# A four-layer graph-attention kernel: unsplit early tiles, and fill-in work moved between tiles

## The chip, the cores and the metric

The kernel runs on one core of one Trainium2 chip. The metric is the device time of one execution in microseconds (us). TensorE is called PE, VectorE DVE, ScalarE ACT, GpSimd POOL and SyncE SP. PE multiplies 128x128 blocks into PSUM; the other engines read and write SBUF and PSUM; engines meet only at semaphores.

## What is computed

Four graph-attention layers in a row on N = 2048 nodes with 128 features, each with layer norm, relu and a residual, all over one 2048 x 2048 adjacency matrix:

```python
h = relu(layernorm(x))
x = x + gat8(h, adj)     # layer 0: 8 heads, elu, then a 1024 -> 128 projection and bias
x = x + gat(h', adj)     # layer 1: one head, gelu
x = x + gat(h'', adj)    # layer 2: one head, elu
x = x + gat(h''', adj)   # layer 3: one head, elu
# one head:
Wh = h @ W;  s1 = Wh @ a1;  s2 = Wh @ a2
e  = leaky_relu(s1[:, None] + s2[None, :], 0.2);  e = where(adj > 0, e, -big)
out = softmax(e, axis=1) @ Wh          # rows without neighbours get the mean of Wh
```

## The kernel before

**How the scores are made.** The exponential of a leaky relu is a maximum of two products. So the unnormalized attention is one DVE instruction per tile: `probs = min(max(rho, t), adjT)`, where rho depends on the destination node (a row spread over all partitions), t on the source node (one value per partition), and adjT is the adjacency, transposed, as 0 or 1. The remaining factor v goes into the stationary side's partner V, a [128 sources, 129] block whose last column gives the softmax denominator. PE then accumulates `probs^T @ V` over the 16 source tiles j. For the exponent's range both factors are shifted by the maximum of s2.

**Passes.** In layer n >= 1 (and in the last head of layer 0) the 16 blocks of destination nodes go in four passes p: p = 0 has 8 blocks (1024 columns), p = 1 has 5 (640), p = 2 two and p = 3 one. The scores of p = 2 and p = 3 are made together, 384 columns at once. `late_unit(n, p, asides)` is PE's loop over the 16 source tiles of a pass; `tiles(n, p, first, end)` makes their scores on DVE. Eight buffers go around, so DVE can be at most eight tiles ahead of PE (in the passes of 384 columns two tiles share a buffer). A dictionary `asides` puts other PE work of the next or the last layer behind source tile j: key (j, 0) means in the middle of the tile's matmuls, (j, 1) behind them.

**The seam between two layers.** The first 8 blocks of nodes of a layer are finished well before the others. Layers 1 and 3 (EARLY) use this: in `early_unit` PE does source tiles 0 to 7 of pass 0 with scores based on a maximum over the first half only; when the second half is known (`take_scores`, `spread_late_max`, `late_center`), ACT rescales the three accumulator banks (`rescale`), and `rest_of_first_pass` goes on with source tiles 8 to 15. Tiles 6 and 7, and 8 and 9, are done bank by bank, so that ACT can rescale one bank while PE fills another. Around it run: `transpose_rows`, `project_rows` (output projection of layer 0), `transpose_normed` (transposes normalized rows), `late_wh` (h @ W with s2, s1), `rows_of_s1` (L697, the s1 of the first half as rows, which ACT copies, SP stores to DRAM and loads spread over the partitions, for rho), `spread_early_max` (L728) and `spread_late_max` (L736), `late_s1` (L707, L712, s1 of the second half, spread by PE), `sum_raw` and `mean_rows` (L721, L519, the mean for rows without neighbours).

**What sets the order.** Each engine's order is written out by hand and nothing is reordered at run time. On DVE, `early_center` (L1805) waits for L728 behind tile 15 of layer 0's 384-column tiles; `add_to_x(1, 3, 0)` (L1707), which waits for `project_rows(3, 0)` (L658), stands between DVE's tiles 2 and 3 of layer 1; `take_scores(n, 2)` (L1789, L1791), which waits for `late_wh(n, 3, 0)` (L690), stands before tile 5, `late_center` (L1825) before tile 6 and `rescale_factors` before tile 7. In layer 3 ACT's `late_mean` makes from the mean the fill (L1283), shifts X (L1289), waits for DVE's `add_fill` (L1843), makes a second fill (L1086), and then evicts pass 0 with 16 instructions in two halves (L1112, L1115); DVE adds each half to X (L1700, L1714).

## Time and profile before

| | us |
|---|---|
| three runs | 748.60, 747.01, 747.28 |
| median | 747.28 |
| the profiled execution | 748.6 |
| its span, first to last instruction | 746.9 |
| PE busy in it | 736.6 |
| DVE busy in it | 625.3 |
| ACT busy in it | 338.2 |

The eight heads of layer 0 take the span up to about 505 us, layer 1 begins at about 543, layer 2 at 617, layer 3 at 680. A busy share says how long an engine had an instruction in flight; PE's matmuls overlap, each lasts longer than the time to the next one. A matmul in fp32 shows as two records, so a block of 128 destinations by one source tile counts 2.

### The profile page before, as it was taken

What the parts mean: (1) busy time and instruction counts of PE and PEld (TensorE: products, weight loads), DVE (VectorE), ACT (ScalarE), POOL (GpSimd) and SP (SyncE); (2) the same over time, 40 slices, a digit from 0 to 9 for tenths busy, and PEclk for the clock granted to TensorE, in tenths of its full rate; (3) what the DMA queues carried; (4) which work ended last, traced back from release to release, by engine and by line L of the source; (5) the groups of instructions that cost most, each with busy time, mean ns of one, the idle gap of its engine ahead of it and who ended that gap; (6) DMA issues with size and microseconds to landing.
All of it is one profiled execution on the core that took longest, in us unless ns stands there. A gap on an engine that the chain in (4) does not pass through costs nothing.

```text
span 746.9 us, 16160 instructions
## 1 busy us (share of the span) xinstructions
PE 736.6 (99%) x6492; PEld 730.3 (98%) x6492; DVE 625.3 (84%) x1067; ACT 338.2 (45%) x931; POOL 16.6 (2%) x38
## 2 busy tenths in 40 slices
PE   8999999999999999999999999999999999999998
PEld 8889999999999999999999999999999999998998
DVE  4999779797787979779796887968987969798878
ACT  4987541452543245244333613453444353644460
POOL 4000000000000000000000000000000000000000
PEclk9999999999999999999999999999999999999999
DMA  9992000000000000000000000000000000000001
GB/s 294 339 384 115 30 29 1 28 0 28 28 0 28 0 28 0 28 28 0 28 0 28 0 28 28 0 0 1 30 2 1 1 29 2 1 1 29 3 1 57
DMA packets 14371, 30.99 MB, mean 41 GB/s; under 512 B 1384, under 2 KB 7680, under 8 KB 14336
## 3 DMA queue, kind: packets, MB, share of 16 engines
q1 hardware_dynamic: 11648, 21.58, 8.2%
q0 software_dynamic: 2688, 8.92, 3.4%
q8 instruction: 24, 0.39, 0.2%
q14 instruction: 11, 0.09, 0.0%
HBM read 29.37 MB, written 1.13 MB: 41 GB/s over the span
## 4 chain that ended last, share of the span: by engine, by line
PE 89%; DVE 5%; ACT 3%; DMA 1%; issue 1%; SPq 0%; DVEq 0%
PE acc L544 56%; PE acc L633 15%; PE acc L570 7%; PE side L748 3%; PE side L488 3%; DVE probs L1610 2%; ACT adjT L908 1%; DVE probs L1608 1%; PE acc L690 1%; DMA W0t<-in_W_t_dram 1%; PE acc L467 1%; ACT V L941 1%; DMA rho<-s_dram 0%; PE side L707 0%; PE side L658 0%
## 5 line engine op out<-in xcount | busy, mean ns | idle before, releaser
L544 PE MATMUL acc<-V,probs 128*128 128x129 f32 x3840 | 436.8, 275 | 2.0 <-DVE probs L1508 1.5
L544 PEld LDWEIGHTS acc<-V,probs 128*128 128x128 f32 x3840 | 432.7, 192 | 2.9 <-DVE V L1452 1.6
L1516 DVE SCALAR_TENSOR_TENSOR probs<-rho,t_now,adjT 128x1024 f32<-128x1024 f32 x238 | 290.0, 1277 | 10.5 <-PE acc L544 8.5
L1610 DVE SCALAR_TENSOR_TENSOR probs<-rho,t_now,adjT 128x640 f32<-128x640 f32 (+4 forms) x163 | 127.9, 839 | 15.4 <-PE acc L570 8.8
L1009 ACT ACTIVATE hpT<-rows 32x256 f32<-32x256 f32 x224 | 92.8, 414 | 66.6 <-DVE rows L1553 64.2
L633 PE MATMUL acc<-V,probs 128*128 128x129 f32 x768 | 91.1, 276 | 0.6 <-DVE probs L1610 0.6
L633 PEld LDWEIGHTS acc<-V,probs 128*128 128x128 f32 x768 | 88.1, 192 | 1.4 <-DVE probs L1610 0.9
L994 ACT ACTIVATE fill<-mean_now,empty 128x128 f32<-128x128 f32 x120 | 36.7, 396 | 92.4 <-DVE den L1529 92.3
L1561 DVE TENSOR_TENSOR X<-X,side 128x512 f32<-128x512 f32 x28 | 19.3, 688 | 63.5 <-PE side L748 63.5
L570 PEld LDWEIGHTS acc<-stage,probs 128*128 128x128 f32 x512 | 58.7, 192 | 2.9 <-issue 2.2
L570 PE MATMUL acc<-stage,probs 128*128 128x129 f32 x512 | 60.4, 276 | 1.1 <-DVE probs L1608 0.9
L633 PE MATMUL acc<-stage,probs 128*128 128x129 f32 x512 | 59.1, 276 | 0.0
L633 PEld LDWEIGHTS acc<-stage,probs 128*128 128x128 f32 x512 | 58.3, 192 | 0.1
L972 ACT ACTIVATE V<-v_now 128x4 f32<-128x4 f32 x28 | 5.9, 209 | 79.8 <-PE side L488 79.8
L974 ACT ACTIVATE V<-side,vy_now 128x128 f32<-128x128 f32 x112 | 31.5, 364 | 0.0
L1538 DVE SCALAR_TENSOR_TENSOR rows<-acc,den,fill 128x128 f32<-128x128 f32 x112 | 30.8, 343 | 0.3
L488 PE MATMUL side<-W,hT 128*128 x224 | 29.6, 275 | 0.0
L748 PE MATMUL side<-Wout,hpT 128*128 x224 | 27.3, 275 | 0.0
L488 PEld LDWEIGHTS side<-W,hT 128*128 128x128 f32 x224 | 27.3, 192 | 0.0
L748 PEld LDWEIGHTS side<-Wout,hpT 128*128 128x128 f32 x224 | 26.1, 192 | 0.0
L908 ACT ACTIVATE adjT<-stage 128x1024 bf16<-128x1024 int32 x24 | 23.9, 1045 | 0.4 <-DMA stage<-in_adj_t_dram 0.4
L1001 ACT ACTIVATE rows<-rows 128x512 f32<-128x512 f32 x28 | 17.5, 630 | 10.3 <-DVE rows L1538 10.2
(234 smaller groups left out, 464.4 us busy)
## 6 DMA issues: line engine op xcount, KB each, us to landing
stage<-in_adj_t_dram SPq DMA_DIRECT2D x24, 512.0 KB, 8.1
rho<-rho_dram POOLq DMA_DIRECT2D x15, 512.0 KB, 3.9
hpT<-in_adj_t_dram SPq DMA_DIRECT2D x4, 512.0 KB, 8.5
xn<-in_adj_t_dram SPq DMA_DIRECT2D x4, 512.0 KB, 9.1
rho<-s_dram SPq DMA_DIRECT2D x3, 512.0 KB, 3.6
X<-in_x_dram SPq DMA_DIRECT2D x2, 512.0 KB, 4.5
W0t<-in_W_t_dram SPq DMA_DIRECT2D x1, 512.0 KB, 5.2
W<-in_L_gnn_W_heads_dram SPq DMA_DIRECT2D x1, 512.0 KB, 6.5
```

The lines of the kernel that those rows point to most:

```text
L488: last = nc.tensor.matmul(side[:, g % 2, k * D:(k + 1) * D], hT[:, j * P:(j + 1) * P], w, start=True, stop=True)
L544: last = nc.tensor.matmul(group(c, k), probs[:, j % RING, k * P:(k + 1) * P], V[:, j, :], start=(j == 0 and k % PER_BANK == 0), stop=(j == ...
L570: last = nc.tensor.matmul(late_group(0, k), slot_of(n, 0, j)[:, k * P:(k + 1) * P], V_of[n % 2][:, j, :], start=(j == 0 and opens_bank(0, ...
L633: last = nc.tensor.matmul(late_group(c, k), slot_of(n, p, j)[:, i * P:(i + 1) * P], v[:, j, :], start=(j == 0 and opens_bank(c, k)), stop= ...
L748: last = nc.tensor.matmul(side[:, b, k * D:(k + 1) * D], hpT[:, 4 * b + k, :], w, start=True, stop=True)
L908: nc.scalar.activation(adjT[:, j, c * CH:(c + 1) * CH], landing(n), ACT.Sign).then_inc(adj_ready, 1)
L974: last = nc.scalar.activation(V[:, 4 * g + k, 0:D], side[:, g % 2, k * D:(k + 1) * D], ACT.Copy, scale=vy_now[:, 4 * g + k:4 * g + k + 1])
L994: ins = nc.scalar.activation(fill[:, k, :], mean_now[:, :], ACT.Copy, scale=empty[:, c, k:k + 1])
L1009: last = nc.scalar.activation(hpT[b:b + Q, :, a:a + Q], rows[a:a + Q, 1, :, b:b + Q], ACT.Copy)
L1516: nc.vector.scalar_tensor_tensor(probs[:, j % RING, :], rho[:, c * CH:(c + 1) * CH], t_now[:, j:j + 1], adjT[:, j, c * CH:(c + 1) * CH], A ...
L1538: ins = nc.vector.scalar_tensor_tensor(rows[:, 0, k, :], group(c, k)[:, 0:D], den[:, 3, k:k + 1], fill[:, k, :], ALU.mult, ALU.add)
L1610: return nc.vector.scalar_tensor_tensor(slot_of(n, p, j)[:, first:end], rho[:, at + first:at + end], t_now[:, j:j + 1], adjT[:, j, at + fi ...
```

## The change

Four things, on PE, ACT and DVE:

- `early_unit` no longer splits a tile into halves; asides stand only behind whole tiles, and several are one tile later or in another order, in both early layers.
- `late_s1` goes from before the rescaled banks to behind tiles 10 and 11; ACT's `late_rho(n, 3)` and `(n, 2)` go behind its scaling of V. In layer 3 `sum_raw` goes from behind tile 10 to behind tile 14, and `mean_rows` from behind tile 14 of pass 0 to behind tile 1 of pass 1.
- In the pass before layers 1 and 3, `rows_of_s1` and (layer 0) `spread_early_max` are later, and `project_rows(1, 1)` earlier.
- DVE's order changes with it in three places of layer 3.

```diff
             def early_unit(n, asides):
                 for j in range(NK - 2):
-                    for half, ks in enumerate((range(0, NK // 2), range(NK // 2, NK))):
-                        early_tile(n, j, ks)
-                        if (j, half) in asides:
-                            asides[(j, half)]()
+                    early_tile(n, j, range(NK))
+                    if j in asides:
+                        asides[j]()
...
             def rest_of_first_pass(n, asides):
-                late_s1(n, 3)
-                late_s1(n, 2)
                 for b, ks in enumerate(banks_of()):
...
                 early_unit(1, {
-                    (0, 1): lambda: (transpose_normed(1, 1, 0, x_written, chunk_no(1, 1, 0)),
-                                     transpose_normed(1, 1, 1, x_written, chunk_no(1, 1, 1))),
-                    (1, 0): lambda: transpose_rows(3, 0, hT_ready, chunk_no(1, 1, 0)),
-                    (1, 1): lambda: (late_wh(1, 1, 0), project_rows(3, 0), late_wh(1, 1, 1),
-                                     transpose_normed(1, 2, 0, x_written, chunk_no(1, 2, 0))),
-                    (2, 1): lambda: (late_wh(1, 2, 0), transpose_normed(1, 3, 0, x_written, chunk_no(1, 3, 0))),
-                    (3, 0): lambda: late_wh(1, 3, 0),
-                    (4, 0): lambda: spread_late_max(1)})
+                    0: lambda: (transpose_normed(1, 1, 0, x_written, chunk_no(1, 1, 0)),
+                                transpose_normed(1, 1, 1, x_written, chunk_no(1, 1, 1))),
+                    1: lambda: (late_wh(1, 1, 0), transpose_rows(3, 0, hT_ready, chunk_no(1, 1, 0)), late_wh(1, 1, 1),
+                                transpose_normed(1, 2, 0, x_written, chunk_no(1, 2, 0))),
+                    2: lambda: (project_rows(3, 0), late_wh(1, 2, 0)),
+                    3: lambda: transpose_normed(1, 3, 0, x_written, chunk_no(1, 3, 0)),
+                    4: lambda: (late_wh(1, 3, 0), spread_late_max(1))})
...
                 early_unit(3, {
-                    (0, 1): lambda: (transpose_normed(3, 1, 1, hT_ready, chunk_no(3, 0, 1)), late_wh(3, 1, 0)),
-                    (1, 1): lambda: (late_wh(3, 1, 1), transpose_normed(3, 2, 0, x_written, chunk_no(3, 2, 0)),
-                                     transpose_normed(3, 3, 0, x_written, chunk_no(3, 3, 0))),
-                    (2, 1): lambda: (late_wh(3, 2, 0), late_wh(3, 3, 0)),
-                    (3, 1): lambda: spread_late_max(3)})
+                    0: lambda: (transpose_normed(3, 1, 1, hT_ready, chunk_no(3, 0, 1)), late_wh(3, 1, 0)),
+                    1: lambda: (late_wh(3, 1, 1), transpose_normed(3, 2, 0, x_written, chunk_no(3, 2, 0))),
+                    2: lambda: (late_wh(3, 2, 0), transpose_normed(3, 3, 0, x_written, chunk_no(3, 3, 0))),
+                    3: lambda: late_wh(3, 3, 0),
+                    4: lambda: spread_late_max(3)})
...
                              (9, 0): lambda: project_rows(1, 0),
-                             (11, 1): lambda: project_rows(1, 1),
-                             (10, 0): lambda: (rows_of_s1(1), spread_early_max(1))})
+                             (10, 1): lambda: project_rows(1, 1),
+                             (11, 1): lambda: rows_of_s1(1),
+                             (13, 1): lambda: spread_early_max(1)})
...
-                    rest_of_first_pass(1, {})
+                    rest_of_first_pass(1, {10: lambda: late_s1(1, 3), 11: lambda: late_s1(1, 2)})
...
-                    rest_of_first_pass(3, {10: lambda: sum_raw(3),
-                                           14: lambda: mean_rows(3, WL[:, 2, 0:D], 1, late_rho_ready, 12)})
+                    rest_of_first_pass(3, {10: lambda: late_s1(3, 3), 11: lambda: late_s1(3, 2), 14: lambda: sum_raw(3)})
...
-                        late_unit(n, 2, {(0, 1): half[1], (4, 0): half[2], (6, 0): half[3], (9, 1): lambda: rows_of_s1(m),
+                        late_unit(n, 2, {(0, 1): half[1], (4, 0): half[2], (6, 0): half[3], (10, 1): lambda: rows_of_s1(m),
...
-                    late_unit(3, 1, {})
+                    late_unit(3, 1, {(1, 1): lambda: mean_rows(3, WL[:, 2, 0:D], 1, late_rho_ready, 12)})
...
                 rescale(n, 1)
                 rescale(n, 2)
+                scale_late_v(n, 12, 16)
+                nc.scalar.activation(v[:, 0:NK, :], v[:, 0:NK, :], ACT.Copy, scale=shift[:, 1:2]).then_inc(v_rescaled, 1)
                 late_rho(n, 3)
                 late_rho(n, 2)
-                scale_late_v(n, 12, 16)
-                nc.scalar.activation(v[:, 0:NK, :], v[:, 0:NK, :], ACT.Copy, scale=shift[:, 1:2]).then_inc(v_rescaled, 1)
...
-                    tiles(n, 1, 0, 4)
+                    tiles(n, 1, 0, 6)
                     if n > 1:
                         mean(n, n)
-                    tiles(n, 1, 4, 8)
+                    tiles(n, 1, 6, 8)
...
-                    tiles(3, 0, 2, 4)
+                    tiles(3, 0, 2, 3)
                     take_scores(3, 1)
                     late_scale(3, 2)
-                    tiles(3, 0, 4, 5)
+                    tiles(3, 0, 3, 5)
                 else:
+                    tiles(3, 1, 8, 10)
                     mean_elu(3)
-                    tiles(3, 1, 8, 11)
+                    tiles(3, 1, 10, 13)
                     add_fill(3)
-                    tiles(3, 1, 11, 16)
-                    for i in range(2):
-                        add_linear(4, 0, i)
-                        add_to_x(4, 0, i)
+                    add_linear(4, 0, 0)
+                    add_to_x(4, 0, 0)
+                    tiles(3, 1, 13, 14)
+                    add_linear(4, 0, 1)
+                    add_to_x(4, 0, 1)
+                    tiles(3, 1, 14, 16)
                     tiles(3, 2, 0, 9)
```

## Rows read from the trace of the kernel before

**Rows 1.** The page: busy time of each engine, and TensorE's granted clock in 40 slices.
```profile
PE 736.6 (99%) x6492; PEld 730.3 (98%) x6492; DVE 625.3 (84%) x1067; ACT 338.2 (45%) x931; POOL 16.6 (2%) x38
...
PEclk9999999999999999999999999999999999999999
```

**Rows 2.** Windows: stretch, its length, busy of PE, PEld, DVE, ACT, POOL, clock, DMA.
```profile
11.40:14.80 3.40, 3.40 (x18) 3.40 (x16) 1.81 (x5) 2.84 (x5) 1.82 (x3) 0.50 1.03 358
```

**Rows 3.** Waits of PE: line waited for, us in total, times, longest.
```profile
PE acc L570 <- DVE probs L1608: 0.9, 3, 0.4
PE acc L633 <- DVE probs L1610: 0.6, 2, 0.3
```

**Rows 4.** Timeline before layer 1: start, us, what, count, [idle before <- releaser].
```profile
535.50 0.27 PE L697 MATMUL acc<-ident,s_cols 128*8 128x128 f32 x1
...
536.03 0.29 DVE L1805 TENSOR_REDUCE neg_e<-acc 128x1 f32<-128x128 f32 x1
...
540.08 0.42 ACT L1093 ACTIVATE rows<-rows 128x256 f32<-128x256 f32 x1 [0.35 <-DVE rows L1673]
...
540.66 1.33 ACT L1215 ACTIVATE rho_wide<-rho,neg_e 128x512 f32<-128x512 f32 x2 [0.17 <-DMA rho<-s_dram]
...
542.14 1.28 DVE L1608 SCALAR_TENSOR_TENSOR probs<-rho_wide,t_early,adjT 128x1024 f32<-128x1024 f32 x1 [0.25 <-ACT rho_wide L1215]
```

**Rows 5.** Timeline of layer 1's early half, tiles 1 to 7.
```profile
548.99 0.39 PE L658 MATMUL side<-Wout,hpT 128*128 128x128 f32 x2
...
549.41 0.29 DVE L1707 TENSOR_TENSOR X<-X,side 128x128 f32<-128x128 f32 x1 [0.82 <-PE side L658]
...
550.48 1.28 DVE L1608 SCALAR_TENSOR_TENSOR probs<-rho_wide,t_early,adjT 128x1024 f32<-128x1024 f32 x1
...
552.22 1.06 PE L570 MATMUL acc<-stage,probs 128*128 128x129 f32 x8
...
553.11 0.39 PE L690 MATMUL acc<-WL,hT 128*128 128x130 f32 x2
...
553.89 1.28 DVE L1608 SCALAR_TENSOR_TENSOR probs<-rho_wide,t_early,adjT 128x1024 f32<-128x1024 f32 x1
...
555.55 0.29 DVE L1825 TENSOR_REDUCE neg_c<-side 128x1 f32<-128x128 f32 x1 [0.38 <-PE side L736]
...
557.61 1.28 DVE L1608 SCALAR_TENSOR_TENSOR probs<-rho_wide,t_early,adjT 128x1024 f32<-128x1024 f32 x1
...
558.94 3.17 PE L570 MATMUL acc<-stage,probs 128*128 128x129 f32 x26
...
560.75 1.16 ACT L1198 ACTIVATE stage<-acc,stage 128x128 f32<-128x128 f32 x4
```

**Rows 6.** Timeline of layer 3's early half, tiles 3 to 7.
```profile
687.28 1.28 DVE L1608 SCALAR_TENSOR_TENSOR probs<-rho_wide,t_early,adjT 128x1024 f32<-128x1024 f32 x1
...
690.22 7.31 PE L570 MATMUL acc<-stage,probs 128*128 128x129 f32 x64
690.42 0.29 DVE L1825 TENSOR_REDUCE neg_c<-side 128x1 f32<-128x128 f32 x1 [0.33 <-PE side L736]
```

**Rows 7.** Timeline of layer 3's last passes.
```profile
712.72 0.28 ACT L1278 ACTIVATE mean_w<-side 128x128 f32<-128x128 f32 x1 [10.63 <-PE side L519]
...
714.31 17.92 PE L633 MATMUL acc<-stage,probs 128*128 128x129 f32 x159
...
715.75 0.24 DVE L1837 SCALAR_TENSOR_TENSOR mean_w<-mean_w 128x128 f32<-128x128 f32 x1
...
720.65 4.06 DVE L1610 SCALAR_TENSOR_TENSOR probs<-rho,t_now,adjT 128x640 f32<-128x640 f32 x5
...
725.36 0.69 DVE L1700 TENSOR_TENSOR X<-X,rows 128x512 f32<-128x512 f32 x1 [0.64 <-ACT rows L1115]
...
727.43 0.69 DVE L1700 TENSOR_TENSOR X<-X,rows 128x512 f32<-128x512 f32 x1 [0.65 <-ACT rows L1115]
...
728.76 3.79 DVE L1610 SCALAR_TENSOR_TENSOR probs<-rho,t_now,adjT 128x384 f32<-128x384 f32 x7
```

## The prediction

> **What bounds the kernel now.** The page comes first: TensorE (PE) has a matmul in flight for 736.6 of 746.9 us, at full clock in all 40 slices [rows 1]. So an edit can save only what PE waits for, and costs whatever it adds to those waits. The list of waits, PE's part, comes next: after the eight-head stage PE waits only for VectorE's (DVE's) masked scores, 0.9 us in 3 waits at line 570 and 0.6 us in 2 at line 633, 1.5 us in all [rows 3]. Third, the timeline, read with the order of the code: which instruction of PE lets DVE go on, and how long before PE needs what DVE makes. DVE is strictly in order, so one early wait holds every later score tile.
>
> Units: 64 matmuls back to back take 7.31 us and one lasts 0.28, so PE issues one every (7.31 - 0.28) / 63 = 0.112 us [rows 6]. A 1024-column tile is 16 of them, 1.79 us; a 640-column tile 10, 1.12; a 384-column tile in the last pass but one 4, 0.45. DVE needs 1.28 us for a tile of 1024 columns [rows 5] and, start to start, (4.06 - 0.88) / 4 = 0.80 for 640 and (3.79 - 0.61) / 6 = 0.53 for 384 [rows 7]. DVE is ahead where tiles are wide, and slower than PE where they have 384 columns.
>
> **The change, place by place.** No matmul is added or removed, so the sum is one of delays. Four places matter. Times in each are read against the old trace, as if nothing earlier had moved; the delays add up since each begins where PE, DVE and ScalarE (ACT) have all moved together.
>
> A. *End of layer 0.* The row of s1 (L697) goes from the middle of tile 10 to the end of tile 11: past 6 matmuls of line 633 and 4 of project_rows(1,1), 10 x 0.112 = 1.12 us later. The spread of the early maximum (L728) goes to the end of tile 13, 18 matmuls later, 2.0 us. DVE's reduction L1805 stands right behind it (536.03) with nothing else to do [rows 4]. From there to the first tile of layer 1 (L1608 at 542.14) DVE is full but for 0.25 us, in which it waits for ACT's L1215. So by DVE the first tile is 2.0 - 0.35 = 1.65 us later (the idle and the overlap of two DVE instructions come off). By ACT: L1093 waits for the delayed DVE, so it starts at 542.06, and L1215, which is behind it, at 542.39 instead of 540.66: 1.73 later. The store and load of s1 are only 1.12 later and drop out of the chain. PE's own transpose L650 and project_rows(2,0) wait for the same DVE work and fit in the same 1.7. Cost 1.73; bounds 1.1 (the s1 chain alone) and 2.0 (no slack taken).
>
> B. *Early half of layer 1.* Two new waits.
> B1: project_rows(3,0) moves from between tiles 1 and 2 to behind tile 2. DVE has finished tile 2 and waits for it (0.82 us idle before L1707) [rows 5]; statistics, normalization and DVE's tile 3 are queued behind. With project_rows gone, PE starts tile 2 0.22 earlier (549.66) and reaches project_rows at 551.44; DVE goes on at 551.44 + (549.41 - 548.99) = 551.86, 2.45 later, and tile 3 (550.48, 1.28 long) is ready at 554.21. PE, free at 552.11, starts it at 554.26 (0.05 us for the signal) instead of 552.22.
> B2: late_wh(1,3,0) and spread_late_max(1) now stand together behind tile 4. Between them lies DVE's take_scores, and DVE's tile 5 is behind that: it starts 553.89 - 553.11 = 0.78 after the matmul of late_wh. With B1, tile 4 ends at 554.26 + 2 x 1.79 + 0.11 (a transpose between) + 0.07 (restart) = 558.01; tile 5 is ready at 558.01 + 0.78 + 1.28 = 560.07 and PE works on it until 561.97. DVE's late_center and tile 6 follow, then tile 7, whose start was 557.61 - 555.55 = 2.06 behind the start of late_center: now 559.98 + 2.06 = 562.04, ready at 563.33. PE resumes with tile 7 at 563.38; it did so at 558.94. Cost of B 4.44; bounds 2.0 (B1 alone, the second hidden) and 4.8.
>
> C. *Late scores and rescaling.* late_s1 gave PE 1.75 us of work (561.95 to 563.70) before the rescaled banks. That cover is gone. What PE then needs is ACT's scaled V (L1198), done at 561.91 in layer 1, where PE is through with bank 2 at 558.94 + 27 x 0.112 = 561.95 [rows 5]; layer 3 has the same order and spacing. Banks 1 and 2 are rescaled while PE does bank 0 (12 matmuls, 1.34 us). So 0 to 0.1 us per layer, and I take 0. The s1 matmuls themselves now lie behind tiles 10 and 11; the second ends at 561.95 + 4 x 1.79 + 1.75 = 570.9, ACT's exponential 1 us later, and PE needs DVE's first tile of the next pass only at 578.0, after 4 more tiles. ACT's scaling of V before late_rho delays nobody.
>
> D. *Early half of layer 3.* transpose_normed(3,3,0) and late_wh(3,3,0) each move one tile on, the spread of the maximum from behind tile 3 to behind tile 4. On DVE take_scores(3,1) and late_scale(3,2) come before tile 3, and wait for ACT's root. So tile 3 gets the old start of tile 4 (687.28), is ready at 688.56, and PE starts at 688.61 instead of 688.22 (690.22, less the spread of 0.22 and a tile). With late_wh(3,3,0) between them tile 4 ends at 688.61 + 0.07 + 2 x 1.79 + 0.22 = 692.48, the spread follows, DVE's L1825 starts 0.42 later at 692.90 (it was 690.42, so 2.48 later), and DVE's tile 7 is ready 2.06 + 1.28 behind that, at 696.25. Until now PE ran 64 matmuls through without a wait [rows 6]. Now it waits for tiles 6 and 7 and gets to late_s1's old place 696.30 + 27 x 0.112 = 699.3 instead of 697.38. Cost 1.91; bounds 1.4 and 2.5. The s1 row of layer 3, 0.45 later, is hidden: ACT gets to it behind other work.
>
> E. *The end.* mean_rows(3) moves from pass 0 into pass 1, behind its tile 1. Old chain: mean kept by ACT long before DVE's mean_elu (715.75), fill, shift, fill_of, then ACT's 16 activations, at whose halves DVE adds (725.36 and 727.43), then the 384-column tiles from 728.76 [rows 7]. New: pass 1 starts 0.22 earlier than 714.31, PE is at mean_rows at 714.09 + 2.23 = 716.32, the mean is kept by 717.2 (ACT's L1278 and L1279, the first 0.28 long, follow PE; before, L1278 stood at 712.72), DVE makes tile 9 from 716.5, when pass 1's tile 1 gives its buffer free, and does mean_elu at 717.33, 1.58 later, and all of the chain with it: adds at 726.94 and, after tile 13, at 729.08. Old order: tiles 11 to 15 were made in the idle time before the adds. New order: tile 13 stands behind the first add and tiles 14, 15 behind the second. DVE is idle from 722.3 to 726.9 and then has 3 more 640-column tiles to make. The 384-column tiles start at 729.08 + 0.72 + 0.61 (the second add, start to start 727.43 to 728.76) + 2 x 0.80 = 732.0, which is 3.24 later. PE waits at tiles 13 and 14 (1.4 us) and once more at tile 9 of the next pass. As DVE is the slower engine in that pass (0.53 against 0.45 us a tile, so its lead is used up by tile 15), its delay reaches the end in full. Cost 3.24; bounds 1.6 (the chain alone) and 3.7.
>
> Each new wait of PE also costs a restart: 26 matmuls take 3.17 us behind a wait [rows 5], against 0.28 + 25 x 0.112 = 3.07 without. That is in the starts above, mostly as 0.07. The Trainium skill (TensorE: Matmul & The Clock Gate, "Step-by-step: what each phase is for") has weight loads pulled ahead of matmuls in flight, by which a restart would be free and the sum 0.5 us smaller. Here the load itself reads the tile that is waited for, so the row decides.
>
> **Sum.** 1.73 + 4.44 + 0 + 1.91 + 3.24 = 11.32 us. The profiled execution: 746.9 + 11.3 = 758.2 of span, and with the 1.7 us around it (748.6 in all) 759.9. The median of the runs shown is 747.28, 1.3 below the profiled one; 747.28 + 11.3 = 758.6 us, which I predict.
>
> **Rivals.**
> 1. *A cost is absorbed in part.* The end has the longest chain over three engines. If the order there costs nothing more than the chain's 1.6 us, or B2 hides behind B1 (2.4 less), the time is 756 to 757; both, 754.5. For it: every number there is a difference of several rows. Against it: DVE's order is fixed and each of its waits can be named.
> 2. *The clock falls.* The one stretch at clock 0.50 (11.4 to 14.8 us) follows a PE wait and very small matmuls [rows 2]. The waits of B and E thin PE's work out again. A like stretch costs up to half its 3.4 us, 1.7: 760.3, and 762 with two. Against it: all later waits, those of [rows 3] included, left the clock at full speed. The same page ("Why this matters for your kernels") warns of idle gaps in mid-kernel for this reason.
> 3. *The change is faster.* Whole tiles, asides only between them, and the s1 matmuls used as filler between tiles 10 and 11 would remove the waits of [rows 3]. All of them with their restarts are 1.5 + 10 x 0.1 = 2.5 us: 744.8. It decides if DVE gets to each new meeting point before PE has need of it. Against it: DVE's 0.82 us of idle time before L1707 is a wait for PE already, and it grows.
> 4. *No effect*, 747.3: all new waits fall into slack. That needs 1.7 us of DVE slack before tile 0, where there is 0.25.
>
> **Chances.** All four places cost about as summed 0.62 (own range 757 to 760); partly absorbed 0.17 (754 to 757); clock 0.09 (760 to 762); something between 748 and 754 0.04; no effect 0.03; faster 0.05. A difference under 0.2% (1.5 us) can't be told from none. Slower by over that 0.92, within 0.03, faster 0.05. The range 754.5 to 761.0 leaves out about 0.15.
>
> **What would show it.** In the new trace: PE idle before project_rows(2,0) and tile 0 of layer 1 with L1608 about 1.7 later against the end of layer 0; over 2 us of PE idle before tile 3 of layer 1; L736 waiting for L1791, then PE waiting at tiles 5 and 7; PE's waits at line 570 near 7 us in sum instead of 0.9; PE waiting at line 633 for DVE's tiles 13 and 14 behind L1700 and L1714 in the last layer, and a DVE idle stretch of over 4 us before the first L1700. Wrong would be a tile 3 without a wait, a last pass that starts no later against PE's pass 1, or a second stretch of half clock.

## The result, and the profile after

The changed kernel takes 760.1 us, median of 4 runs (758.54 to 760.25); the kernel before 747.94, median of 4 (747.01 to 749.06). The ratio is 1.0157, 95% interval 1.0136 to 1.0178: slower by 1.6%. The profiled execution of after took 758.93 us with a span of 757.3. Forecast were 758.6 us and a range of 754.5 to 761.0.

The page of after, busy times and granted clock:

```profile
PE 739.0 (98%) x6492; PEld 731.0 (97%) x6492; DVE 625.0 (83%) x1067; ACT 338.4 (45%) x931; POOL 16.6 (2%) x38
...
PEclk9999999999999999999999999999999999999999
```

The instructions are as many as before and as long [rows 1]. What grew is the time between them, and PE's waits say where:

```profile
PE acc L570 <- DVE probs L1604: 5.4, 8, 2.0
PE acc L630 <- DVE probs L1606: 2.9, 5, 1.3
PE acc L647 <- DVE rows L1679: 1.6, 1, 1.6
...
PE side L733 <- DVE late_max L1787: 0.8, 2, 0.5
```

Columns: line waited for, us in total, times, longest. The two waits of [rows 3] were 0.9 and 0.6; they are 5.4 and 2.9 now, the wait at L647 is new, and that at L733 was 0.3: 10.7 us in all for 1.8. (That 0.3, and 0.2 for ACT at L690, stand in the list of before too; [rows 3] and the prediction's 1.5 us leave them out.) (Lines of after are 3 or 4 lower than before: L1608, L1610, L633, L736, L1791, L1707 became L1604, L1606, L630, L733, L1787, L1703; L570 stayed.)

To see what each place cost, I cut the span of PE at marks that both kernels have: the last head of layer 0, tile 0 and tile 7 of layers 1 and 3, the end of pass 0, the last matmul. Each column of this table, which is my own working from the traces, is the time up to its mark, in us; the change's places A, B, D and E fall into one column each, C into the two columns behind tile 7.

| kernel | heads done at | to tile 0, layer 1 (A) | to tile 7 (B) | to end of pass 0 (C) | to tile 0, layer 3 | to tile 7 (D) | to end of pass 0 (C) | to last matmul (E) | to the end | sum behind the heads |
|---|---|---|---|---|---|---|---|---|---|---|
| before | 506.85 | 36.72 | 15.37 | 18.94 | 102.19 | 14.40 | 19.73 | 28.97 | 3.76 | 240.08 |
| after | 505.54 | 38.30 | 19.88 | 19.07 | 102.27 | 16.26 | 19.74 | 32.45 | 3.76 | 251.71 |

In layer 3 `mean_rows` (0.22 us) left the column of C for that of E; with it put back, C costs 0.23 there and E 3.26 rather than 3.48. The sum is 11.6 us longer. That the span grew by only 10.4 (746.9 to 757.3) is due to the head stage, which was 1.3 us longer in the profiled execution of before: the half clock of [rows 2] is not in that of after.

The timeline of after shows each place; columns are start, us, what, count, and in brackets the idle time before and who ended it. Ahead of layer 1:

```profile
535.31 0.27 PE L694 MATMUL acc<-ident,s_cols 128*8 128x128 f32 x1
...
536.73 0.29 DVE L1801 TENSOR_REDUCE neg_e<-acc 128x1 f32<-128x128 f32 x1 [2.04 <-PE acc L725]
...
540.95 1.32 ACT L1211 ACTIVATE rho_wide<-rho,neg_e 128x512 f32<-128x512 f32 x2
542.07 0.41 PE L647 MATMUL acc<-ident,rows 128*128 128x128 f32 x2 [1.58 <-DVE rows L1679]
542.41 1.28 DVE L1604 SCALAR_TENSOR_TENSOR probs<-rho_wide,t_early,adjT 128x1024 f32<-128x1024 f32 x1
```

DVE stands 2.04 us before the reduction, which in [rows 4] had no wait, because PE now sends the spread only behind tile 13. Most of that delay, 1.58 us, reaches tile 0 of layer 1. Layer 1's early half:

```profile
551.72 0.39 PE L655 MATMUL side<-Wout,hpT 128*128 128x128 f32 x2
552.14 0.29 DVE L1703 TENSOR_TENSOR X<-X,side 128x128 f32<-128x128 f32 x1 [3.27 <-PE side L655]
...
553.21 1.28 DVE L1604 SCALAR_TENSOR_TENSOR probs<-rho_wide,t_early,adjT 128x1024 f32<-128x1024 f32 x1
554.55 2.05 PE L570 MATMUL acc<-stage,probs 128*128 128x129 f32 x16 [2.00 <-DVE probs L1604]
...
558.36 0.39 PE L687 MATMUL acc<-WL,hT 128*128 128x130 f32 x2
...
559.13 1.28 DVE L1604 SCALAR_TENSOR_TENSOR probs<-rho_wide,t_early,adjT 128x1024 f32<-128x1024 f32 x1
...
560.46 2.72 PE L570 MATMUL acc<-stage,probs 128*128 128x129 f32 x22 [0.77 <-DVE probs L1604]
...
563.72 1.49 PE L570 MATMUL acc<-stage,probs 128*128 128x129 f32 x11 [0.53 <-DVE probs L1604]
```

Where [rows 5] had DVE wait 0.82 us for project_rows, it waits 3.27, and PE then waits 2.00 for the tile 3 queued behind. The second meeting, late_wh at 558.36, gives PE two more waits, at tiles 5 and 7. In layer 3 the 64 matmuls without a gap of [rows 6] are broken the same way, by waits at tiles 3 and 7:

```profile
693.59 2.05 PE L570 MATMUL acc<-stage,probs 128*128 128x129 f32 x16 [0.46 <-DVE probs L1604]
...
697.72 2.86 PE L570 MATMUL acc<-stage,probs 128*128 128x129 f32 x22
697.92 0.29 DVE L1821 TENSOR_REDUCE neg_c<-side 128x1 f32<-128x128 f32 x1 [0.38 <-PE side L733]
...
701.31 0.94 PE L570 MATMUL acc<-stage,probs 128*128 128x129 f32 x6 [0.73 <-DVE probs L1604]
```

The 22 matmuls of tile 5 and of tile 6's first bank take 2.86 us where 0.28 + 21 x 0.112 = 2.63 would do, so tile 6 is awaited for a moment too. The last passes look so:

```profile
724.39 0.29 DVE L1833 SCALAR_TENSOR_TENSOR mean_w<-mean_w 128x128 f32<-128x128 f32 x1
...
724.98 3.19 ACT L1279 ACTIVATE fill<-mean_w,minus_one,empty 128x128 f32<-128x128 f32 x8 [0.55 <-DVE mean_w L1834]
...
727.17 0.89 DVE L1606 SCALAR_TENSOR_TENSOR probs<-rho,t_now,adjT 128x640 f32<-128x640 f32 x1 [0.23 <-PE acc L630]
728.20 1.23 DVE L1839 TENSOR_TENSOR X<-X,fill 128x1024 f32<-128x1024 f32 x1
734.04 0.69 DVE L1696 TENSOR_TENSOR X<-X,rows 128x512 f32<-128x512 f32 x1 [4.62 <-ACT rows L1111]
...
735.38 0.88 DVE L1606 SCALAR_TENSOR_TENSOR probs<-rho,t_now,adjT 128x640 f32<-128x640 f32 x1
...
738.44 6.52 PE L630 MATMUL acc<-stage,probs 128*128 128x129 f32 x56 [0.74 <-DVE probs L1606]
```

DVE is idle 4.62 us in front of the first add of the last layer and only then makes tiles 13 to 15 of pass 1, for which PE waits.

### The profile page after: what moved, and what is told of

Read it like the earlier page. It is cut to its first block, busy times and chain, and to the rows that moved or that the text cites. A ratio compares the mean times of both kernels' runs of the same rounds, so it can differ in the third digit from the quotient of the medians.

```text
span 757.3 us, 16160 instructions
## 1 busy us (share of the span) xinstructions
PE 739.0 (98%) x6492; PEld 731.0 (97%) x6492; DVE 625.0 (83%) x1067; ACT 338.4 (45%) x931; POOL 16.6 (2%) x38
## 4 chain that ended last, share of the span: by engine, by line
PE 86%; DVE 8%; ACT 4%; issue 1%; POOL 0%; DVEq 0%; POOLq 0%; ACTq 0%
PE acc L544 55%; PE acc L630 13%; PE acc L570 6%; PE side L745 3%; PE side L488 3%; DVE probs L1606 3%; DVE probs L1604 2%; ACT adjT L904 1%; PE acc L509 1%; PE acc L687 1%; ACT V L937 1%; DVE stats L1717 1%; PE acc L467 1%; DVE rows L1669 0%; PE side L704 0%
## 5 line engine op out<-in xcount | busy, mean ns | idle before, releaser
L1606 DVE SCALAR_TENSOR_TENSOR probs<-rho,t_now,adjT 128x640 f32<-128x640 f32 (+4 forms) x163 | 127.7, 838 | 15.7 <-ACT rho L1184 6.9
L630 PE MATMUL acc<-V,probs 128*128 128x129 f32 x768 | 91.2, 276 | 0.6 <-DVE probs L1606 0.6
L630 PEld LDWEIGHTS acc<-V,probs 128*128 128x128 f32 x768 | 88.2, 192 | 1.4 <-DVE probs L1606 0.9
L570 PEld LDWEIGHTS acc<-stage,probs 128*128 128x128 f32 x512 | 59.0, 192 | 8.4 <-DVE probs L1604 5.7
L570 PE MATMUL acc<-stage,probs 128*128 128x129 f32 x512 | 61.6, 277 | 5.5 <-DVE probs L1604 5.4
L630 PE MATMUL acc<-stage,probs 128*128 128x129 f32 x512 | 60.2, 276 | 2.3 <-DVE probs L1606 2.3
L630 PEld LDWEIGHTS acc<-stage,probs 128*128 128x128 f32 x512 | 58.7, 192 | 3.0 <-DVE probs L1606 2.9
```

The lines of the kernel that those rows point to most:

```text
L570: last = nc.tensor.matmul(late_group(0, k), slot_of(n, 0, j)[:, k * P:(k + 1) * P], V_of[n % 2][:, j, :], start=(j == 0 and opens_bank(0, ...
L630: last = nc.tensor.matmul(late_group(c, k), slot_of(n, p, j)[:, i * P:(i + 1) * P], v[:, j, :], start=(j == 0 and opens_bank(c, k)), stop= ...
L1606: return nc.vector.scalar_tensor_tensor(slot_of(n, p, j)[:, first:end], rho[:, at + first:at + end], t_now[:, j:j + 1], adjT[:, j, at + fi ...
```

## The experiments

A kernel named u_ is the changed kernel with one place of the change undone; c_alone, b_fill and b_two start from the kernel before. Times are medians; the ratio is to the kernel before, run beside it. Stage times are columns of the table above. As some executions of a kernel lose about 1.6 us to the clock and others do not (below), and medians mix the two, what a place costs is read from the stages.

### Place A undone: u_seam0

```diff
-                             (10, 1): lambda: project_rows(1, 1),
-                             (11, 1): lambda: rows_of_s1(1),
-                             (13, 1): lambda: spread_early_max(1)})
+                             (11, 1): lambda: project_rows(1, 1),
+                             (10, 0): lambda: (rows_of_s1(1), spread_early_max(1))})
```

> The changed kernel, but in the last pass but one of layer 0 the s1 row, the spread of the early maximum and project_rows(1,1) are back where they were before the change. Theory (each place adds its own delay, place A 1.6 us in the trace): 1.6 us faster than the changed kernel, so about 10.1 us slower than before; L1801 follows the last tile of layer 0 at once and the first L1604 of layer 1 is 1.6 us earlier after the start of the late layers. Rival (the later waits of layer 1, 4.5 us, contain this delay, since PE and DVE wait there for each other anyway): no gain, 11.7 us slower than before, and the waits of PE before tiles 3 and 5 to 7 grow by 1.6 us in sum.

758.11 us, ratio 1.014 (1.0123 to 1.0157). The stage fell from 38.30 to 37.20, by 1.10 of the 1.58. The rest is the other chain, the row of s1 through a store and a load:

```profile
539.76 1.33 ACT L1210 ACTIVATE rho_wide<-rho,neg_e 128x512 f32<-128x512 f32 x2 [0.66 <-DMA rho<-s_dram]
...
541.24 1.28 DVE L1603 SCALAR_TENSOR_TENSOR probs<-rho_wide,t_early,adjT 128x1024 f32<-128x1024 f32 x1 [0.73 <-ACT rho_wide L1210]
```

ACT waited 0.66 us for the DMA and DVE 0.73 for ACT, against 0.17 and 0.25 in [rows 4]. From the end of the row's copy to ACT's start it was 5.04 us here and 4.57 in the kernel before. So place A is where the prediction put it, and what it returns when undone depends on that transfer of the execution. The traces kept of other kernels bear this out: with the old order in this place the stage took 36.72, 36.79, 36.98, 37.15 and 37.20 us in five kernels, with the new one 38.30 to 38.34 in all nine. The trace of before is the shortest of the five, so the price of A is 1.1 to 1.6 us.

### Place B: project_rows alone (u_project), and all of it in whole tiles (u_whole)

```diff
 u_project
-                    1: lambda: (late_wh(1, 1, 0), transpose_rows(3, 0, hT_ready, chunk_no(1, 1, 0)), late_wh(1, 1, 1),
-                                transpose_normed(1, 2, 0, x_written, chunk_no(1, 2, 0))),
-                    2: lambda: (project_rows(3, 0), late_wh(1, 2, 0)),
+                    1: lambda: (transpose_rows(3, 0, hT_ready, chunk_no(1, 1, 0)), late_wh(1, 1, 0), late_wh(1, 1, 1),
+                                project_rows(3, 0), transpose_normed(1, 2, 0, x_written, chunk_no(1, 2, 0))),
+                    2: lambda: late_wh(1, 2, 0),
 u_whole: as u_project, and
-                    2: lambda: late_wh(1, 2, 0),
-                    3: lambda: transpose_normed(1, 3, 0, x_written, chunk_no(1, 3, 0)),
-                    4: lambda: (late_wh(1, 3, 0), spread_late_max(1))})
+                    2: lambda: (late_wh(1, 2, 0), transpose_normed(1, 3, 0, x_written, chunk_no(1, 3, 0))),
+                    3: lambda: late_wh(1, 3, 0),
+                    4: lambda: spread_late_max(1)})
```

> The changed kernel, but project_rows(3,0) is back between tiles 1 and 2 of layer 1 (behind whole tile 1, after the second late_wh). Theory: only the wait before tile 3 goes (2.16 us and 0.10 of restart in the trace of the changed kernel, less nothing), the waits around spread_late_max stay: 2.1 to 2.3 us faster than the changed kernel, 9.5 us slower than before. Rival (the two waits of layer 1 are one and the same lateness of DVE, so that DVE being early at tile 3 also shortens those at tiles 5 to 7): up to 4.5 us faster than the changed kernel. Second rival (it comes back at tile 4): no gain.

> The changed kernel with layer 1's tiles still unsplit, but each step that DVE waits for put as early as whole tiles allow: project_rows(3,0) behind tile 1, transpose_normed(1,3,0) behind tile 2, late_wh(1,3,0) behind tile 3, spread_late_max behind tile 4. Theory (the cost is the place of the steps, not that tiles are whole): it keeps only what spread_late_max loses by coming at the end of tile 4 instead of its middle, 0.9 us, so 3.6 us faster than the changed kernel, 8.1 slower than before; no wait before tile 3, one of about 1.2 us before tile 7. Rival (unsplit tiles themselves cost, by making DVE's partner steps wait for a whole tile each time): under 2 us faster than the changed kernel.

u_project: 756.47 us, ratio 1.0131 (1.0115 to 1.0148), stage 17.86: 2.02 of place B is project_rows. u_whole: 755.04 us, ratio 1.0104 (1.0087 to 1.0121), stage 16.41: 3.47 of the 4.51 is gone with every tile still whole. Its PE around the old waits:

```profile
552.27 2.05 PE L570 MATMUL acc<-stage,probs 128*128 128x129 f32 x16
...
559.99 6.19 PE L570 MATMUL acc<-stage,probs 128*128 128x129 f32 x52 [0.73 <-DVE probs L1604]
```

No wait of two us is left before tile 3, and one of 0.73 before tile 7. So three quarters of B is not in whole tiles, but in which tile boundary DVE's producer stands behind. The 1.04 us that stay against before are what whole tiles cost here: `spread_late_max` can stand behind tile 4 but no longer in its middle, and its matmuls come 12.60 us behind the start of tile 0 (556.17) instead of 11.55.

### Place D undone: u_layer3

```diff
-                    1: lambda: (late_wh(3, 1, 1), transpose_normed(3, 2, 0, x_written, chunk_no(3, 2, 0))),
-                    2: lambda: (late_wh(3, 2, 0), transpose_normed(3, 3, 0, x_written, chunk_no(3, 3, 0))),
-                    3: lambda: late_wh(3, 3, 0),
-                    4: lambda: spread_late_max(3)})
+                    1: lambda: (late_wh(3, 1, 1), transpose_normed(3, 2, 0, x_written, chunk_no(3, 2, 0)),
+                                transpose_normed(3, 3, 0, x_written, chunk_no(3, 3, 0))),
+                    2: lambda: (late_wh(3, 2, 0), late_wh(3, 3, 0)),
+                    3: lambda: spread_late_max(3)})
...
-                    tiles(3, 0, 2, 3)
+                    tiles(3, 0, 2, 4)
                     take_scores(3, 1)
                     late_scale(3, 2)
-                    tiles(3, 0, 3, 5)
+                    tiles(3, 0, 4, 5)
```

> The changed kernel, but in layer 3's early half transpose_normed(3,3,0), late_wh(3,3,0) and spread_late_max are back behind tiles 1, 2 and 3, and DVE takes the scores behind tile 3, as before the change (tiles stay unsplit). Theory (place D is 1.86 us up to tile 7 and 0.2 behind it): 2.0 us faster than the changed kernel, 9.7 us slower than before at the same clock; PE goes from tile 3 to the end of bank 0 without a wait. Rival (unsplit tiles cost something themselves here): less than 1.5 us faster.

The stage is 14.39, as before (14.40), and the next column 19.62 for the 19.74 of after: 1.87 + 0.12 = 1.99 us given back, with every tile of layer 3 still whole: there, whole tiles by themselves cost nothing. The median is 758.15 us (ratio 1.0145, 1.0129 to 1.016). All four of its executions lost some clock, on which more below; 759.99, the median of the changed kernel run beside it (after_again), is of such an execution too, and 1.84 us longer.

### Place E: the order of tiles 13 to 15 (u_order), and the mean (u_chain)

```diff
 u_order
                     add_fill(3)
+                    tiles(3, 1, 13, 16)
                     add_linear(4, 0, 0)
                     add_to_x(4, 0, 0)
-                    tiles(3, 1, 13, 14)
                     add_linear(4, 0, 1)
                     add_to_x(4, 0, 1)
-                    tiles(3, 1, 14, 16)
 u_chain
-                    late_unit(3, 1, {(1, 1): lambda: mean_rows(3, WL[:, 2, 0:D], 1, late_rho_ready, 12)})
+                    late_unit(3, 1, {})          # mean_rows behind tile 15 of pass 0
...
-                    tiles(3, 1, 8, 10)
                     mean_elu(3)
+                    tiles(3, 1, 8, 10)
                     tiles(3, 1, 10, 13)
                     add_fill(3)
```

> The changed kernel, but in layer 3 DVE makes tiles 13 to 15 of pass 1 before both additions to X, as before the change; mean_rows stays in pass 1. Theory (of the end's 3.26 us half is the later chain over ACT and half DVE's order): 1.65 us faster than the changed kernel, 10.0 us slower than before; PE has no wait at tiles 13 and 14 of pass 1, and the first 384-column tile comes 1.65 us earlier. Rival (the whole of it is the later mean_rows, whatever DVE does in between): no gain. Second rival (all of it is DVE's order): 3.2 us faster.

> The changed kernel, but in layer 3 mean_rows is at the end of pass 0 (behind tile 15) and DVE's mean_elu comes before tiles 8 and 9 of pass 1, so that the chain mean, fill, shift, fill, eviction starts as early as before; DVE's tiles 13 to 15 stay behind the additions. Theory (the end's 3.26 us are the chain, 1.59, and DVE's order, 1.67, which add): 1.6 us less from pass 1 to the last matmul, about 30.8 us instead of 32.4 there. Rival (with tiles 13 to 15 behind the additions the order alone costs the whole): no gain. Second rival (with the chain early the order costs nothing): 3.2 us less.

u_order: 756.95 us, ratio 1.0136 (1.0119 to 1.0153); the last stage fell from 32.45 to 30.78, by 1.67. PE's waits for tiles 13 and 14 are gone:

```profile
727.79 15.35 PE L630 MATMUL acc<-stage,probs 128*128 128x129 f32 x136
```

u_chain: 758.49 us, ratio 1.0151 (1.0135 to 1.0166); the last stage fell to 32.20, by 0.25 where 1.6 was expected. That is a miss. Its DVE and ACT:

```profile
722.25 0.24 DVE L1834 SCALAR_TENSOR_TENSOR mean_w<-mean_w 128x128 f32<-128x128 f32 x1
...
722.79 3.19 ACT L1280 ACTIVATE fill<-mean_w,minus_one,empty 128x128 f32<-128x128 f32 x8 [0.94 <-DVE mean_w L1835]
...
726.81 0.89 DVE L1607 SCALAR_TENSOR_TENSOR probs<-rho,t_now,adjT 128x640 f32<-128x640 f32 x1 [0.23 <-PE acc L630]
727.61 1.22 DVE L1840 TENSOR_TENSOR X<-X,fill 128x1024 f32<-128x1024 f32 x1
733.45 0.69 DVE L1697 TENSOR_TENSOR X<-X,rows 128x512 f32<-128x512 f32 x1 [4.61 <-ACT rows L1112]
```

DVE takes up the mean at 722.25 instead of 724.39, and ACT has made the fill by 726. But add_fill stands behind tile 12, and tile 12 cannot start before PE gives back its buffer, at 726.81. So add_fill starts at 727.61, 0.6 earlier than in after, of which 0.36 is what this trace was ahead already at the end of pass 0, and the adds follow it at the same distance. The trace of after shows why: there the fill is ready at 724.98 + 3.19 = 728.17 and DVE is through with tile 12 at 727.17 + 0.89 = 728.06, so two causes of nearly equal length end together, the late mean and "tiles 10 to 12 before add_fill" (it was 8 to 10). With the first taken away add_fill still starts 1.6 us behind its fill. That the second holds it back alone is read from these rows; it was not undone by itself.

### Place C alone: c_alone

```diff
-                late_s1(n, 3)
-                late_s1(n, 2)
+                if n == 3:
+                    late_s1(n, 3)
+                    late_s1(n, 2)
...
-                    rest_of_first_pass(1, {})
+                    rest_of_first_pass(1, {10: lambda: late_s1(1, 3), 11: lambda: late_s1(1, 2)})
...
+                (ACT: for n == 1, late_rho(n, 3) and (n, 2) behind the scaling of V)
```

> The kernel before, with only this of the change and only in layer 1: late_s1 behind tiles 10 and 11 of pass 0 instead of ahead of tile 8, and ACT's late_rho behind its scaling of V. Theory (late_s1 covered the wait for ACT's scaled V; without it PE waits 0.05 us and restarts in 0.07, and 0.08 more is lost after it): 0.1 to 0.2 us slower than before in the stretch from tile 7 to the end of pass 0, not to be told from before in the runs. Rival (the rescaling of banks 1 and 2 is uncovered too): 0.5 to 1 us slower. Second rival (the matmuls of s1 fill waits where they now stand): faster.

747.51 us over 10 runs, ratio 1.0005 (0.9995 to 1.0014). In the trace the stage of C is 19.06 against 18.94: 0.12 us, less than the times can tell. Where the s1 matmuls now stand they fill no wait: the stage is not shorter by anything.

### The clock: after_again, k_warm and k_warm_again

Of the 5 executions of the first run, 2 have a mean granted clock of 1.0 (spans 757.3 and 756.9, with the 1.6 us around them 758.9 and 758.5) and 3 have 0.998 (spans 758.3 to 758.6); the median, 760.1, is one of these. after_again is the changed kernel once more. k_warm and k_warm_again, one kernel run twice, put 8 matmuls of the identity (16 records), whose result nobody reads, into the wait before tile 3:

```diff
-                    2: lambda: (project_rows(3, 0), late_wh(1, 2, 0)),
+                    2: lambda: (project_rows(3, 0), late_wh(1, 2, 0), keep_warm(8, side[:, 1, 0:P])),
```

> The changed kernel itself, once more. In its first five executions two had spans of 756.9 and 757.3 us at a mean clock of 1.000 and three 758.3 to 758.6 at 0.998. Theory (a stretch at half clock of 3.4 us follows the long wait of PE before tile 3 of layer 1 in some executions, as the trace with place A undone shows at 553.8 us, and costs 1.3 to 1.6 us there): the same two groups, a span near 757 at clock 1.000 and one near 758.5 at 0.998, about half of the executions in each; where the profiled one is at 0.998 its slow stretch lies either at the start or behind tile 3. Rival (the lower clock belongs to the start of the kernel, as in the profile of before, and the change has nothing to do with it): the kernel before, in the same job, shows 0.998 as often.

> The changed kernel with 8 identity matmuls (16 records, 1.7 us, into an idle bank, result unused) on PE in the wait before tile 3 of layer 1, which is 2.16 us long. Theory (that wait lets the clock fall): all executions at 1.000 but for starts, spans of 757 us throughout, so a median about 1.3 us below the changed kernel's where that is in its 0.998 group; without the clock's part the time is the same within 0.3 us, since the matmuls fit in the wait. Rival (start): the share at 0.998 is as in the changed kernel.

> The kernel with 8 identity matmuls in the wait before tile 3 of layer 1, once more, to tell whether the matmuls keep the clock up. So far 1 of its 5 executions was at 0.998, against 6 of 10 of the changed kernel and 1 of 22 of the kernel before in the last two jobs. Theory (the fall comes from the long wait, and the matmuls fill it): at most 1 of the new executions at 0.998. Rival (they don't keep it up): about 3 of 5.

after_again: 759.99 us, ratio 1.0161 (1.0147 to 1.0175), 3 of 5 executions at 0.998. Its profiled execution is one of them. The stretches around the wait before tile 3 (stretch, length, busy and count for PE, PEld, DVE, ACT, POOL, clock, DMA share, GB/s):

```profile
550.00:554.50 4.50, 2.51 (x23) 2.32 (x22) 2.61 (x9) 1.25 (x5) 0.00 (x0) 1.00 0.00 0
554.50:557.90 3.40, 3.40 (x18) 3.40 (x18) 1.38 (x2) 0.06 (x1) 0.00 (x0) 0.50 0.00 0
```

The same stretches in the first profile of after:

```profile
550.00:554.50 4.50, 2.55 (x23) 2.36 (x22) 2.25 (x7) 1.68 (x7) 0.00 (x0) 1.00 0.00 0
554.50:557.90 3.40, 3.35 (x29) 3.35 (x30) 1.75 (x5) 0.28 (x1) 0.00 (x0) 1.00 0.00 0
```

The same program, with the same wait, did 18 matmuls in 3.4 us in one execution and 29 in the other; the granted clock was 0.50 (1.2 GHz) there, 1.00 (2.4 GHz) here. Stage B is 21.47 instead of 19.88: 1.59 us, and the other stages behind the heads agree within 0.1. Two more traces with this wait are of executions at 0.998, those of u_seam0 and u_layer3. Both show it in the same place, again with a stage B of 21.47; in u_seam0 it is

```profile
553.80:557.20 3.40, 3.40 (x18) 3.40 (x17) 1.33 (x2) 0.16 (x1) 0.00 (x0) 0.50 0.00 0
```

The other three traces with the wait (after, u_order, u_chain) are at 1.00 there, with 19.86 to 19.88. A loss can lie elsewhere too: the traces of before and c_alone, also at 0.998, have their stretch at 0.50 near 12 us, at the start of the kernel. k_warm has in the wait

```profile
552.16 1.95 PE L509 MATMUL side<-ident 128*128 128x128 f32 x16
...
554.31 1.38 PE L570 MATMUL acc<-stage,probs 128*128 128x129 f32 x10 [0.21 <-DVE probs L1604]
```

and stages as long as those of after at full clock (B 19.85 and 19.86). It took 758.56 us (ratio 1.0153, 1.014 to 1.0167) and 758.73 (1.0154, 1.014 to 1.0168); 1 of its 10 executions was at 0.998, against 6 of 10 of the changed kernel. The kernel before, run beside these experiments, had it in 4 of 43 executions (1 of 15 beside after_again), which speaks against the rival that such executions belong to the start of any kernel. All this points to the idle time of PE before tile 3 as what lets the clock fall: with it filled, nothing moves but the number of such executions. That it is the cause is not shown, for three reasons. Ten against ten executions is few (u_project and u_whole, which have no such wait, had 1 of 8; u_seam0, u_order, u_chain and u_layer3 with it 7 of 16). The share also differs between the series in which kernels were run together: beside k_warm, with 1 of 5, the changed kernel and u_layer3 had 7 of 9, but beside k_warm_again u_chain, with the wait and unfilled, had 0 of 4, so that the 0 of 5 of k_warm_again says little. And b_fill, below, has no such wait and 5 of 11 executions at 0.997; where it loses its clock was not seen, as its profiled execution is at 1.0.

### Against the kernel before: b_fill and b_two

If the place behind which a producer stands is what costs, the kernel before should gain by moving its own. b_fill sends spread_late_max(1) half a tile earlier and puts the first two 384-column tiles before the adds; b_two keeps that last part and makes, in both early layers, DVE's tile 1 ahead of the late divide, with ACT's scaling of its factor to match.

```diff
 b_fill (from before)
-                    (4, 0): lambda: spread_late_max(1)})
+                    (3, 1): lambda: spread_late_max(1)})
...
-                    for i in range(2):
-                        add_linear(4, 0, i)
-                        add_to_x(4, 0, i)
-                    tiles(3, 2, 0, 9)
+                    tiles(3, 2, 0, 1)
+                    add_linear(4, 0, 0)
+                    add_to_x(4, 0, 0)
+                    tiles(3, 2, 1, 2)
+                    add_linear(4, 0, 1)
+                    add_to_x(4, 0, 1)
+                    tiles(3, 2, 2, 9)
 b_two (from before): the second hunk, and in layers 1 and 3
-                    late_exp_rows(1, 3, 0)
                     scale_early_v(1, 1, 4)
+                    late_exp_rows(1, 3, 0)
...
-            tiles(1, 0, 0, 1)
+            tiles(1, 0, 0, 2)
             late_denominators(1, 3)
...
-            tiles(1, 0, 1, 2)
```

> The kernel before with two edits: spread_late_max(1) behind tile 3 of layer 1 instead of inside tile 4, and in the last layer the first two 384-column tiles on DVE before the first and the second addition to X, in its idle times of 0.64 and 0.65 us. Theory (the model of the prediction: what DVE waits for sooner, PE waits for less): 0.35 us less up to tile 7 (its wait of 0.25 us and restart of 0.10 go) and about 0.4 us less in the last pass, where PE waits some 0.08 us for each of the last five tiles: 0.7 us faster than before, at the same clock. Rival (the last pass is bound by PE, its small gaps belong to the buffers): 0.3 us faster.

> The kernel before with three edits: DVE makes tiles 0 and 1 of layers 1 and 3 one behind the other, before the last denominators of the layer before (with ACT scaling V for tiles 1 to 3 ahead of the exponential that now comes later); and the 384-column tiles in DVE's idle times at the end, as in the other run. Theory: PE's waits before tile 1 go, 0.44 us in layer 1 and 0.38 in layer 3, and 0.4 us at the end, 1.2 us faster than before at the same clock, if tile 2 comes no later than it did. Rival (the work put behind tile 1 holds up tile 2 or the transposes by as much): 0.4 us faster, by the end alone.

b_fill: 746.67 us over 11 runs, ratio 0.9998 (0.9988 to 1.0007): not told from before. Its stages gained what was expected (0.24, 0.10 and 0.38 us), but 5 of its 11 executions were at 0.997 and about 1.6 us longer. The median, one of the other six, is 0.6 below that of before; the ratio, in which all executions count, shows nothing of it.

b_two: 746.05 us over 11 runs, ratio 0.9984 (0.9975 to 0.9993), 10 of 11 at full clock. Stages: 0.45 less in layer 1, 0.37 in layer 3, 0.38 at the end, 1.20 as expected. (The stage to tile 0 of layer 1 was 0.26 longer in its trace, since ACT waited 0.43 us for the DMA instead of 0.17; in b_fill it was 0.44 longer, with a wait of 0.60.) DVE makes two tiles without a break:

```profile
540.88 2.48 DVE L1608 SCALAR_TENSOR_TENSOR probs<-rho_wide,t_early,adjT 128x1024 f32<-128x1024 f32 x2 [0.51 <-ACT rho_wide L1215]
```

and PE's list of waits has 0.7 us in 2 waits at L570 instead of 0.9 in 3. Its ratio lies 0.16% below that of the kernel before, with an interval that leaves out 1; the prediction had called a difference under 0.2% one that can't be told from none, so the stages carry this more than the times. Against the changed kernel it is 1.7% less (1.0157 / 0.9984).

## Why the prediction was right, and where it was not

The mechanism held at each of the four places by trace, and undoing each gave time back, though of E only 1.92 of 3.26 us. By the prediction's own steps:

| step | forecast | traced | by undoing it |
|---|---|---|---|
| A, spread and s1 late | 1.73 | 1.58 | 1.10 (its transfer was slow) |
| B, both meetings | 4.44 | 4.51 | 3.47 (in whole tiles) |
| of it project_rows | 2.05 | | 2.02 |
| C, cover of late_s1 | 0 | 0.13 (layer 1), 0.23 (layer 3) | 0.12 (layer 1 alone) |
| D, layer 3 | 1.91 | 1.86 | 1.99, of which 0.12 in C's column |
| E, end | 3.24 | 3.26 | 1.67 + 0.25 |
| sum | 11.32 | 11.63 | |

Traced is after less before, by the columns, with `mean_rows` put back; with 0.08 between the layers and the rounding they make up the sum. It is 0.31 above the forecast: C adds 0.36, A takes 0.15 off, and the rest is small.

- **The median, 1.5 us above the forecast: the step that failed is rival 2's chance.** At full clock the changed kernel took 758.5 and 758.9 us, which is the forecast of 758.6; the other three executions took 760.0 to 760.3. The prediction priced a fall of the clock (up to 1.7 us, 760.3) and gave it 0.09, because "all later waits, those of [rows 3] included, left the clock at full speed". But the longest of those was 1.49 us (at 21.85, before a DVE tile of the first head) and in [rows 3] 0.4, and B1 adds one of 2 us: the rows said nothing about a wait of that length. In 6 of 10 executions some clock was lost; in the one of them that was profiled it cost 1.59, right behind the predicted wait. So the same prediction that named the wait should have weighed the clock by its length. The Trainium skill (TensorE: Matmul & The Clock Gate, "Why this matters for your kernels") warns of throughput drops from idle gaps of PE between bursts in mid-kernel. The traces agree with that much, with 554.5 to 557.9 at 0.50 behind a wait of 2.0 us; the gap here is shorter than those that the table row names, and the measurement decides.
- **A was mis-sized by 0.15.** Counted from the end of the head stage, ACT's L1211 starts 1.60 later where 1.73 was forecast. The 0.17 that it stood for the DMA in [rows 4] was already taken off. What the prediction missed is on DVE: with `project_rows(1, 1)` earlier, the two additions to X behind the reduction take 0.88 us in a row (537.25, L1703) where they took 1.02 (536.55, L1707), the second waiting for that projection, and everything behind them comes 0.14 earlier.
- **C was taken as nothing and cost 0.13 in layer 1 and, less the 0.12 that came back with D, 0.11 in layer 3.** In layer 1 PE now stands 0.05 before the rescaled banks and the rest is 0.08 longer, in after and in c_alone alike. The step's 0 was wrong by a bit more than its own bound of 0.1 a layer.
- **B held, and its halves too.** project_rows 2.05 against 2.02, and B2 2.4 against 2.49 (by difference; undoing it in whole tiles returned 1.45). PE's wait of 2.00 at tile 3, its waits at tiles 5 and 7 and at L733 for L1787 are the rows named beforehand. PE's waits at L570 were to be near 7 us in sum; they are 5.4, with 0.8 more at L733 and the restarts beside.
- **D and E held in size; E's inside did not.** In D the waits stand at tiles 3 (0.46) and 7 (0.73), with little at tile 6, which the prediction named beside 7. The prediction split it into a chain of 1.6 and an order of 1.65. The order is 1.67. The chain's 1.6 has two causes of nearly equal length, and the prediction named one. It reads a chain through its latest input and does not ask who is second. The sum is not hurt, but whoever repairs the kernel by that split gains 0.25 and not 1.6.
- **The restart** behind a wait: 2.05 us for 16 matmuls at 554.55 against 0.28 + 15 x 0.112 = 1.96, so 0.09. It was 0.10 in [rows 5]. The Trainium skill (TensorE: Matmul & The Clock Gate, "Step-by-step: what each phase is for") has loads pulled ahead of matmuls in flight, by which this would be free; here the load itself takes the awaited tile (the PEld rows at L570 wait for DVE like those of PE), and the measurement decides.

Rival 3, faster by 2.5 us, counted ten restarts where [rows 3] has five waits, so its price was 2.0. It named its own deciding point: that DVE reaches each new meeting before PE has need of it. At tiles 3, 5 and 7 of layer 1 it did not. Rival 1 would have had E or B2 partly hidden, and neither was.

What stays open: whether the wait before tile 3 is what lets the clock fall, and where b_fill's executions at 0.997 lose theirs; and, of E, what undoing the second of the two nearly equal causes, or both, gives, which was not run. 0.08 us of the sum lies between the layers (102.19 and 102.27); other kernels with the change have 102.17 to 102.30, so it is no more than the spread between traces.

## What to carry to other kernels

On a kernel that keeps one engine busy for 98% of the time, moving a filler by one tile costs a tile's length if the other engine meets it there and was already the one waiting; look for the instruction that the idle engine waits for (0.82 us before L1707 in [rows 5]), and move it only earlier. When taking out a suspected cause, first look for a second one that is as long: two equal covers make each of them look free. And price a new idle gap of TensorE twice, once as the gap and once, with a chance, as what the granted clock may do behind it.

## What the runs showed of the hardware

- A wait of 2.0 us of a PE otherwise at work was followed by 3.4 us at clock 0.50 in three of six traced executions; filled with unread matmuls, in neither of two. Each time it cost 1.6 us, near half of 3.4. Of one program 6 of 10 executions had a mean clock of 0.997 or 0.998, of the filled one 1 of 10. Behind the wait of 1.34 us at tile 9 of the 384-column pass (746.30 in after) the clock was 1.00 in each profile with it, and behind the 1.49 at 21.85 of before too.
- The store and load of the s1 row took 4.57 us in one execution and 5.04 in another, and ACT's wait behind it was 0.17, 0.24, 0.43, 0.60 and 0.66 in five kernels with the same order in that place. A stage that hangs on a transfer differs by that between executions.
